# Softmax of a two-layer attention tower: subtraction, exponential, sum and scaling by halves of six heads

## What was changed

Each of the four steps becomes two instructions of 294 elements, one per half of six heads. The subtraction, the exponential and the scaling signal each half by its own semaphore; the sum signals after its second half. The next tile's scores wait for the subtraction's second half, and the transposes of a half wait for that half's scaling. The maximum and the reciprocal stay whole.

```diff
-                pe.wait_ge(sub_ready, n)
+                pe.wait_ge(sub_ready[1], n)
...
-                pe.wait_ge(p_ready, n + 1)
                 for half in range(2):
+                    pe.wait_ge(p_ready[half], n + 1)
                     for g in range(3):
...
-                act.wait_ge(sub_ready, n + 1)
-                p = probs[n % 2][:, :, 0:S]
-                nc.scalar.activation(p, p, ACT.Exp).then_inc(exp_ready, 1)
+                for half in range(2):
+                    act.wait_ge(sub_ready[half], n + 1)
+                    p = probs[n % 2][:, 6 * half:6 * half + 6, 0:S]
+                    nc.scalar.activation(p, p, ACT.Exp).then_inc(exp_ready[half], 1)
...
-                nc.vector.tensor_tensor(probs_view(n), score_view, spread(mx), ALU.subtract
-                                        ).then_inc(sub_ready, 1)
+                for half in range(2):
+                    nc.vector.tensor_tensor(probs_view(n)[:, half], score_view[:, half], spread(mx)[:, half],
+                                            ALU.subtract).then_inc(sub_ready[half], 1)
...
-                dve.wait_ge(exp_ready, n + 1)
-                nc.vector.tensor_reduce(psum[:].rearrange("p (b h) -> p b h", b=2), probs_view(n), AX.X, ALU.add
-                                        ).then_inc(sum_ready, 1)
+                for half in range(2):
+                    dve.wait_ge(exp_ready[half], n + 1)
+                    last = nc.vector.tensor_reduce(psum[:, 6 * half:6 * half + 6], probs_view(n)[:, half], AX.X, ALU.add)
+                last.then_inc(sum_ready, 1)
...
-                nc.vector.tensor_tensor(probs_view(n), probs_view(n), spread(rsum), ALU.mult).then_inc(p_ready, 1)
+                for half in range(2):
+                    nc.vector.tensor_tensor(probs_view(n)[:, half], probs_view(n)[:, half], spread(rsum)[:, half],
+                                            ALU.mult).then_inc(p_ready[half], 1)
```

More of the change, by code:

```diff
@@ L260, in build @@
         mx_ready = sem("mx_ready")
-        sub_ready = sem("sub_ready")
-        exp_ready = sem("exp_ready")
+        sub_ready = [sem(f"sub_ready{u}") for u in range(2)]
+        exp_ready = [sem(f"exp_ready{u}") for u in range(2)]
         sum_ready = sem("sum_ready")
         rsum_ready = sem("rsum_ready")
-        p_ready = sem("p_ready")
+        p_ready = [sem(f"p_ready{u}") for u in range(2)]
         ptr_done = [sem(f"ptr_done{u}") for u in range(2)]
```

## The program it belongs to

```python
h = _L0_tok_ref(x, L0_tok_W)                       # 64 x 49 x 192
h = _layernorm(h + _L0_attn_ref(h, ...), axis=-1)  # causal, 12 heads of 16 channels
h = _layernorm(h + _L0_ffn_ref(h, ...), axis=-1)   # router, low-rank terms, 12 heads
# in both layers, per image and head:
probs = softmax(scores, axis=-1)                   # 49 x 49
y = einsum('bhij,bhjd->bhid', probs, v)
```

## Where the time went without the edit

| What | Value |
|---|---|
| median of 3 runs | 452.47 us |
| profiled execution | 451.54 us, span 449.7 us |
| PE (TensorE matmul) | 408.8 us busy, 91% |
| DVE (VectorE) | 294.5 us busy, 65%, 783 instructions |
| ACT (ScalarE) | 232.3 us busy, 52%, 727 instructions |
| subtraction, line 770 | 64 of 772 ns |
| exponential, line 653 | 64 of 714 ns |
| sum, line 775 | 64 of 756 ns |
| scaling, line 784 | 64 of 802 ns |
| chain that ended last | PE 76%, ACT 8%, DVE 7%, issue 4%, DMA 3% |

### One profiled run, no edit

How to read it: one execution, slowest core, us unless ns; L and a number is a source line. 1 busy time by engine, 2 the same in 40 slices (tenths; PEclk the granted TensorE clock), 3 DMA queues, 4 the chain that set the end, 5 groups by cost and what they waited for, 6 DMA issues and landing times.

```text
span 449.7 us, 13552 instructions
## 1 busy us (share of the span) xinstructions
PE 408.8 (91%) x5270; PEld 360.2 (80%) x5270; DVE 294.5 (65%) x783; ACT 232.3 (52%) x727; POOL 116.7 (26%) x237
## 2 busy tenths in 40 slices
PE   4993998999989999999999999999998999988974
PEld 3883886888878988889888898878987888886863
DVE  7042556756687767867587776786758758777662
ACT  1241456455465665555655556555555555454442
POOL 1011112230242223422333222343123321423122
PEclk9996899999999999999999999999999999998875
DMA  8552120101111111211111112110000000000010
GB/s 260 139 168 65 48 78 20 49 18 34 47 32 55 52 47 28 62 26 39 48 45 44 56 43 56 30 29 19 17 16 21 26 19 11 24 24 20 16 31 23
DMA packets 24377, 21.23 MB, mean 47 GB/s; under 512 B 16302, under 2 KB 20625, under 8 KB 24250
## 3 DMA queue, kind: packets, MB, share of 16 engines
q1 hardware_dynamic: 23738, 19.65, 15.4%
q10 hardware_dynamic: 576, 0.73, 0.5%
HBM read 13.13 MB, written 2.41 MB: 35 GB/s over the span
## 4 chain that ended last, share of the span: by engine, by line
PE 76%; ACT 8%; DVE 7%; issue 4%; DMA 3%; SPq 1%; POOLq 0%; POOL 0%; ACTq 0%; DVEq 0%
PE ps L414 11%; PE ps L484 10%; PE ps L497 7%; PE ps L472 7%; PE ps L508 6%; PE ps L519 5%; PE ps L449 4%; PE ps L453 4%; PE ps L451 4%; PE ps L436 3%; PE ps L438 3%; PE ps L520 3%; DVE mx L763 2%; PE ps L540 2%; DMA vbd<-vrow 2%
## 5 line engine op out<-in xcount | busy, mean ns | idle before, releaser
L763 DVE TENSOR_REDUCE mx<-ps 113x12 f32<-113x588 f32 x64 | 49.3, 770 | 81.0 <-PE ps L472 80.0
L378 POOL TENSOR_SCALAR kbd<-k,const 64x294 f32<-64x294 f32 x128 | 69.1, 549 | 99.5 <-ACT q L646 92.0
L667 ACT COPY pt<-ps 113x339 f32<-113x339 f32 x128 | 50.7, 445 | 52.1 <-PE ps L497 51.8
L385 POOL TENSOR_SCALAR shift<-mv,rstd 128x1 f32<-128x1 f32 (+1 forms) x50 | 13.2, 264 | 219.2 <-ACT rstd L702 219.2
L414 PE MATMUL ps<-tokw,xs 128*128 128x192 f32 (+1 forms) x300 | 58.0, 347 | 8.9 <-DVE res L791 5.0
L775 DVE TENSOR_REDUCE psum<-probs 113x12 f32<-113x588 f32 x64 | 48.4, 756 | 22.1 <-ACT probs L653 21.2
L414 PEld LDWEIGHTS ps<-tokw,xs 128*128 128x128 f32 (+1 forms) x300 | 51.9, 201 | 10.8 <-DVE res L791 6.5
L497 PE MATMUL ps<-const,probs 113*113 113x113 f32 x384 | 52.1, 274 | 2.7 <-DVE probs L784 2.4
L784 DVE TENSOR_TENSOR probs<-probs,rsum 113x588 f32<-113x588 f32 x64 | 51.3, 802 | 2.2
L508 PE MATMUL ps<-pt,vbd 113*32 113x49 f32 x1536 | 45.1, 231 | 8.3 <-DMA vbd<-vrow 6.9
L508 PEld LDWEIGHTS ps<-pt,vbd 113*32 113x32 f32 x1536 | 37.0, 152 | 19.0 <-issue 7.8
(11 more groups left out here) (79 smaller groups left out, 706.2 us busy)
## 6 DMA issues: line engine op xcount, KB each, us to landing
xs<-in_x SPq DMA_DIRECT2D x24, 384.0 KB, 4.3
vbd<-vrow SPq DMA_DIRECT2D x160, 18.4 KB
out<-o SPq DMA_DIRECT2D x24, 96.0 KB, 1.7
tail<-in_pos SPq DMA_DIRECT2D x1, 656.0 KB, 16.4
tokw<-in_tokw ACTq DMA_DIRECT2D x3, 192.0 KB, 3.5
w<-in_w SPq DMA_DIRECT2D x1, 472.5 KB, 9.9
xs<-in_x SPq DMA_DIRECT2D x3, 128.0 KB, 3.4
p<-in_p SPq DMA_DIRECT2D x2, 145.5 KB
```

The source lines that it names most:

```text
L378: last = nc.gpsimd.tensor_scalar(L.kbd[t % 2][:, e], L.k[:, :, at:at + T], kmask[:, e:e + 1], 1.0, ALU.mult, ALU.mult)
L667: nc.scalar.copy(pt[n % 2][:, 3 * half:3 * half + 3, :].rearrange("p g i -> p (g i)"), ps[0:PP, 2 + half, 0:3 * PP]).then_inc(pt_ready[hal ...
L763: nc.vector.tensor_reduce(mx[:].rearrange("p (b h) -> p b h", b=2), score_view, AX.X, ALU.max).then_inc(mx_ready, 1)
```

## Expected

TensorE, busy for 91% of the span, was taken as the bound; 1.7 us lost against 1.0 to 1.7 us gained left 0 to 0.7 us lost: 452.7 us predicted, range 450.0 to 455.5 us.

## On the chip

Run time stayed within half a per cent, down by 0.4%.

The kernel with halves takes 450.88 us, the median of 20 runs, against 452.81 us for 20 runs of the kernel before: a ratio of 0.996, 95% interval 0.9941 to 0.998. The profiled execution took 449.41 us, with a span of 447.6 us.

A forecast was written before the change was run, and what follows sets the result against it.

The forecast's parts named there:

- The step that failed: In 8 places TensorE waits 5.0 us for the residual sum; three extra VectorE instructions each were to lose 8 x 0.21 = 1.7 us.
- The price of an instruction: On VectorE each extra instruction was to cost about 0.07 us: 0.21 us per tile, 13 us over 64 tiles, nearly all in idle time.
- The heavier loss that the prediction feared: VectorE's 0.21 us reach TensorE in some 25 tiles instead of 8, through residual and router steps, giving 457.5 us.
- The gain that was named: At the long wait for probabilities near the end, 430.63 to 433.55 us, halves were to save 0.65 us.
- the terms named for it: About 0.3 us from the sum's earlier start and 0.45 us from the scaling, less 0.07 us for the extra instruction.
- The other three waits for the probabilities: TensorE's three shorter waits for the scaled probabilities, 0.8 us together, of which half may go.
- The forecast of a sum that starts earlier: Where the softmax is waited for, the first half's sum starts under the second half's exponential, taking off about 0.3 us.

## Looking back

### Why the prediction was wrong

The forecast was no change, 0 to 0.7 us lost; the kernel became 0.4% faster (450.88 us for 452.81, interval of the ratio 0.9941 to 0.998). The time lay in the stated range, its direction was missed.

**Main cause.** In five of the 64 tiles (14, 40, 48, 56 and 62) VectorE has nothing left to do while ScalarE takes the exponential, and the next tile's maximum follows the scaling without a wait, its scores being ready; TensorE ends up waiting behind this chain of exponential, sum, scaling and maximum. There halves let the sum start under the exponential, and each of the five steps from one maximum to the next becomes 0.25 to 0.32 us shorter, 1.47 us together. With halves in these five tiles alone the kernel took 450.49 us against 452.84 (ratio 0.997, 0.9945 to 0.9995); with halves in all other tiles and these five whole it took 454.27 us (1.0026, 1.0005 to 1.0048). So what the softmax itself gains comes from five tiles, and the rest of the change costs time: in the profiles the other steps at full clock became 0.8 us longer together. The two sums leave a gain of some 0.7 us of the 1.9; the rest is not found in the steps (behind the last maximum the two profiles ran at different clocks), and the end of this section takes it up.

**The step that failed** was the one that booked the places where TensorE waits for the residual sum, a VectorE instruction behind the maximum and the subtraction. The prediction took all eight as places "where VectorE holds TensorE up", with sum, scaling and subtraction in a row, and charged each three extra instructions, 0.21 us, 1.7 us together. In one of the eight VectorE goes from the sum to the residual sum without a break, and only there did the wait grow by nearly that much (0.17 us). In four the row is cut: VectorE stands idle ahead of the maximum until TensorE has written the scores (0.41 to 0.75 us), so only the subtraction's extra instruction reaches TensorE, and the wait grew by 0.06 us each. The remaining three, the longest with 0.91 us each, are the ends of the chains of tiles 14, 40 and 48. They begin with a wait: at tile 40 VectorE stood idle for 0.53 us ahead of the sum until the exponential ended, and behind that came the scaling, the next maximum, the subtraction, the residual sum and TensorE's wait. A chain that begins with a wait for another engine gets shorter by overlap, where the same chain on a full engine gets longer by the extra instructions. The evidence was in the profile before. VectorE's sums waited 21.2 us for the exponential, in 33 places. In 27 of these VectorE then stood idle again for 0.4 us or more ahead of the next maximum, in all but one until TensorE had written the scores, and one is the last tile, with no maximum behind it; the other five are the tiles of the gain. In two tiles (23 and 29) the maximum followed at once but the sum had not waited, and their steps grew by 0.13 and 0.10 us.

**The price of an instruction was right, the bill too high.** A pair of halves of the subtraction lasts 0.84 us where the whole took 0.77, so 0.07 us each, as forecast. The waits in the five other places grew by 0.4 us together, where 5 x 0.21 = 1.1 us had been charged. In the three long ones the wait itself grew from 0.91 to 1.05 us, half of it by the subtraction's extra instruction and half because TensorE came to it 0.07 us sooner; the time lost there is 0.07 us against 0.25 to 0.32 gained ahead of the maximum. The heavier loss that the prediction feared, 0.21 us in some 25 tiles, did not come: the 52 other steps at full clock lost 0.8 us together.

**The gain that was named was right in size, and partly for another reason.** Near the end the wait for tile 62's probabilities fell from 1.64 to 0.96 us; 0.65 us were forecast (the terms named for it add up to 0.68). At tile 40 the 0.32 us are 0.25 from the overlap of exponential and sum, 0.13 from the scaling, less 0.05 for the sum's second instruction. The forecast of a sum that starts earlier was right; what the scaling got back there was not foreseen and is told below. No run split the four steps one at a time, so this division is read from the timelines alone. The other three waits for the probabilities, 0.72 us together, had been expected to lose half; they went altogether, and one of 0.17 us came in the last tile.

**The tail of the profile misleads.** From tile 62's maximum to the end the profile after is 3.6 us shorter, since TensorE's granted clock stays at its full level (2.4 GHz) for 14 us of it and stood at half (1.2 GHz) from 4 us on in the profile before. With halves in the last four tiles alone the same short wait (0.97 us) was followed by half clock, and the ratio was 0.998 with 1 in its interval. The clock level is worth something: five products without use put into that wait, with the softmax whole, held it full for 11 us and gave 450.98 us against 452.98. The halves do not hold it reliably.

**What stays open.** The prediction's sum has no term for the clock, and part of the gain goes with it. The runs of the whole change had a mean granted clock of 0.959, against 0.955 and 0.956 for two other sets of runs of the kernel before. With the five products without use the mean clock was 0.009 higher and the time 2.0 us shorter; by that rate 0.004 are worth some 0.9 us, an estimate, about half of the 1.9. The traces hint at a reason: half clock behind tiles 15, 41 and 49 costs 1.7 us each time, and over all eight profiles it came in 7 of 15 such places where the tile ahead was whole, and in none of the 9 where it went by halves. But behind tile 7 it came in two profiles with that tile whole and in two with it by halves, and the kernels with halves in the first 60 tiles or in the five had no higher mean clock (0.955 both). So whether the halves bring the clock or chance does is not decided.

### What to carry to other kernels

Before charging a split with its extra instructions, look at what ended the idle time ahead of the chain: a sum that waits for another engine can gain from halves, one behind a full queue pays 0.07 us per instruction. Then look at what stands behind it: here 33 sums waited for the exponential, and only the five gained where the next maximum followed the scaling without a wait of its own. Split only there; with halves in the other 59 tiles alone the kernel took 454.27 us against 452.84. Compare the two profiles step by step between equal instructions, and don't take a tail that ran at another clock for an effect of the change.

### What the runs showed of the hardware

**Scaling and GpSimd delay one another.** In the kernel before 13 of 64 scalings lasted 0.88 us or more instead of 0.77, and in each GpSimd's normalisation had begun 0.15 to 0.23 us earlier; all five tiles of the gain are among them. Of the subtractions, whose scores lie in PSUM, 16 began while GpSimd had been running for 0.1 us or more, and none lasted over 0.774 us. At tile 40 the normalisation took 0.49 us and the scaling 0.96. In the kernel after the scaling came first by 0.13 us: its pair took 0.84 us and the normalisation 1.00. The Trainium skill says in "GPSIMD Engine Reference", section "1. Specifications", that GpSimd shares its SBUF interfaces with VectorE, with contention where a VectorE instruction has two SBUF inputs; the scaling has two, and the trace agrees. At tile 40 the scaling began 0.19 us sooner behind the exponential's start and the normalisation 0.09 us later, and the cost moved to an engine that TensorE did not wait for. It can go the other way: at tile 53 of the kernel after GpSimd had begun 0.10 us ahead of the scaling's pair, which took 1.09 us, and that step became 0.25 us longer; the next gave 0.24 back. The recorded starts do not tell all, as at tile 30 of the kernel before the normalisation had begun 0.11 us earlier, yet it took 1.09 us and the scaling 0.77.

**TensorE's clock can fall behind a short wait and comes back.** Behind tile 41 TensorE waits 0.91 us for the residual sum and then runs the twelve products of a block. Timelines of the kernel before and of the one with halves in the last four tiles, in which nothing differs there but the clock:

```profile
296.91 2.22 PE L414 MATMUL ps<-tokw,xs 128*128 128x192 f32 x12 [0.91 <-DVE res L791]
```

```profile
297.53 3.90 PE L422 MATMUL ps<-tokw,xs 128*128 128x192 f32 x12 [0.91 <-DVE res L825]
```

The same products took 1.68 us longer, with a granted clock of 0.57 from 297.5 to 301.5 us and 1.00 again from 302 us on; TensorE was busy for 3.97 of those 4 us at the lower level. The same wait of the same length was followed by half clock in one execution and not in the other. The Trainium skill, "TensorE: Matmul & The Clock Gate", section "Part 1: The HAM clock gate (the "warmup" mystery)", names the two levels of 1.2 and 2.4 GHz and says that activity releases the lower one; the trace agrees, as the full clock came back behind those busy 4 us, and the six transposes of tile 62 took 1.45 us at half clock and 0.83 at full. With half clock in the last 16 us of its profile the five-tile kernel still had a span of 447.5 us, against 449.7 in that of the kernel before, which ran its own last 17 us at half.
